# The router of an expert layer: the weights become the loaded operand, and the logits are turned back

## The chip, the cores and the metric

The kernel runs on one core of a Trainium2 chip. The metric is the device time of one execution in microseconds (us). Before the change it is 2746.99 us, the median of three runs that lie between 2742.33 and 2747.55 us.

A core has engines that each work through a queue of their own in order and meet only at semaphores: TensorE (PE: matmuls and transposes), VectorE (DVE), ScalarE (ACT), GpSimd (POOL) and SyncE (SP, which here only starts DMAs). A matmul on PE has two operands: one of them is loaded into the array first (the profile shows the loads as an engine of its own, PEld), and the columns of the other are then moved through. A matmul of 32-bit floats appears in the trace as two instructions; they are called halves below.

## The reference, cut to what matters

The program is two layers of a graph network over 6250 nodes with 256 features. Each layer has a graph stage, an attention stage and a stage of experts. The change is in the router (gate) of the first layer's experts, which stands between that layer's attention and its experts:

```
xn = (x - mean(x)) / sqrt(var(x) + eps)          # each node's 256 features
gate_logits = xn @ gate_w + gate_b               # 256 features -> 16 experts
topk_vals, topk_idx = top_k(gate_logits, 2)
topk_w = softmax(topk_vals)
moe = sum over the two chosen experts e of topk_w[e] * (relu(xn @ w1[e] + b1[e]) @ w2[e] + b2[e])
```

The kernel runs only the chosen experts. So behind the logits and the choice it must also rank the tokens of each expert and write, for every expert, the list of its tokens; the experts then fetch their rows by these lists.

## The kernel before, in words

The nodes are padded to T = 49 tiles of P = 128 rows, and the gate takes them in C = 7 chunks of CT = 7 tiles. `E` is 16, and the 256 features are KB = 2 blocks of 128. All of it is in the method `gate`, which writes each engine's queue in a function of its own; no scheduler moves anything, so the order in the text is the order on the engine, and only semaphores (`wait_ge`) hold an engine back. `after(engine, sem, n)` is a wait that is left out for n below 1.

For a tile, the steps are these. DVE takes its statistics (`sums`, L1426, and `moments`, L1432). For the seven tiles of a chunk at once ACT takes the square root of the variances (`root`, L1387), and DVE the reciprocal and the shift (`scales`, L1437 and L1439). ACT writes the normalised tile to XN (`apply`, L1391). PE transposes its two blocks into the PSUM bank `turned`, in two halves (`turn`, L1646); ACT copies the bank to the SBUF buffer `xxt` (`copy_xxt`, L1396); and PE multiplies (`gate`, L1654): the turned tile, 128 by 128 for each block, is the loaded operand, the 16 columns of `gate_w` move through it, and 128 rows of 16 logits come out in the bank `logit_ps`, four halves a tile. `turned` and `xxt` have two buffers each, taken by the tile's parity.

From here on DVE works by chunks: it adds the bias to the logits of seven tiles (`bias`, L1449), finds the two largest with their first positions (`best` to `choose`), notes which experts were taken (`take`, L1484, and `carry`, L1490). PE counts with eight small matmuls how many earlier tokens chose the same expert (`rank`, L1661 to L1664), DVE reads that (`own`, L1496) and, a chunk later, writes tables of marks (`mark`, L1531).

DVE's queue is a loop over the chunks c, from 1 on, whose passes mix four chunks: the statistics of chunk c, the choice for chunk c-2, the ranks of chunk c-3 and the marks of chunk c-4. A pass begins with the statistics of one tile, `bias(c-2)` and `own(c-3)`, and ends with `scales(c)` and `carry(c-2)`. ACT's queue has for each chunk its `root`, the normalisation of its first tile, then by turns one normalisation and the copy of the tile before, and at its end the copy of the chunk's last tile. PE's queue has for each chunk c the ranks of chunk c-2, and then by turns the turning of a tile and the gate of the tile before, with the chunk's last gate at its end. So in these two queues all tiles of a chunk are finished before anything of the next chunk is begun.

Behind the last chunk DVE alone reads the sums, POOL and ACT have little or nothing to do, the lists are built, and the expert stage begins when they are written. SP loads the first experts' weights and stores the normalised rows beside all this.

Of the kernel before, what the change touches and what calls it, by code (L numbers as in the profile page):

```python
# [24 lines left out]
P = 128  # L25
D = 256
KB = D // P
N_NODES = 6250
T = -(-N_NODES // P)
# [9 lines left out]
E = 16  # L39
# [19 lines left out]
def after(eng, sem, n):  # L59

    if isinstance(n, int) and n <= 0:
        return
    eng.wait_ge(sem, n)
# [184 lines left out]
class Kernel:  # L248
# [1038 lines left out]
    def gate(self):  # L1287

        nc, io = self.nc, self.io
        X = self.X  # L1290
        XN = self.XN
        CT = 7
        C = T // CT
# [4 lines left out]
        with ExitStack() as ctx:  # L1298
# [8 lines left out]
            rs = s.sb("rs", [P, T])  # L1307
            shift = s.sb("shift", [P, T])
            xxt = [s.sb(f"xxt{i}", [P, KB, P]) for i in range(2)]
            logits = s.sb("logits", [P, CT, E])  # L1310
            less = s.sb("less", [P, CT, E])
            marked = s.sb("marked", [P, CT, E])
# [37 lines left out]
            list_bank = s.bank("list_ps")  # L1350
            list_ps = list_bank[:, 0:2 * MAX_TILES].rearrange("p (k n) -> p k n", k=2)
            column_ps = s.bank("column_ps")
            names = """consts_in stats_ready var_ready sd_ready rs_ready shift_ready xn_ready turned_ready xxt_ready logit_done ready chosen ranked counted
                placed gap_ready gap_exp chain mark_ready high_ready high_by_act high_by_dve high_used rows_out"""
            (consts_in, stats_ready, var_ready, sd_ready, rs_ready, shift_ready, xn_ready, turned_ready, xxt_ready, logit_done, ready, chosen, ranked, counted,
             placed, gap_ready, gap_exp, chain, mark_ready, high_ready, high_by_act, high_by_dve, high_used, rows_out) = [s.sem(n) for n in names.split()]
            CH = 14
            PL = 7
# [6 lines left out]
            with nc.Block() as block:  # L1365
# [18 lines left out]
                def _(act):  # L1384
# [4 lines left out]
                    def apply(t):  # L1389
                        act.wait_ge(shift_ready, t // CT + 1)  # L1390
                        nc.scalar.activation(XN[:, KVW * t:KVW * t + D], X[:, D * t:D * t + D], ACT.Identity, bias=shift[:, t:t + 1], scale=rs[:, t:t + 1]).then_inc(xn_ready, 1)  # L1391

                    def copy_xxt(t):
                        act.wait_ge(turned_ready, t + 1)
                        after(act, logit_done, t - 1)
                        nc.scalar.copy(xxt[t % 2][:, :, :], turned[t % 2][:, :, :]).then_inc(xxt_ready, 1)  # L1396

                    for c in range(C):
                        root(c)
                        apply(CT * c)  # L1400
                        for t in range(CT * c + 1, CT * c + CT):
                            apply(t)
                            copy_xxt(t - 1)
                        copy_xxt(CT * c + CT - 1)
                    act.wait_ge(gap_ready, 1)
                    nc.scalar.activation(self.gap_e[:, :], gap[:, :], ACT.Exp).then_inc(gap_exp, 1)
                    for c in by_act:
# [233 lines left out]
                def _(pe):  # L1641
# [6 lines left out]

                    def gate(t):
                        pe.wait_ge(xxt_ready, t + 1)  # L1650
                        if t % CT == 0:
                            after(pe, chosen, CH * (t // CT - 2) + 1)
                        for b in range(KB):
                            last = nc.tensor.matmul(logit_ps[t // CT % 2][:, t % CT, :], xxt[t % 2][:, b, :], gate_w[:, b, :], start=(b == 0), stop=(b == KB - 1))  # L1654
                        last.then_inc(logit_done, 1)

                    def rank(c):
                        pe.wait_ge(chosen, CH * c + 13)
# [6 lines left out]

                    pe.wait_ge(consts_in, 48)
                    pe.wait_ge(ready, 5)
                    for c in range(C):
                        if c >= 2:
                            rank(c - 2)  # L1670
                        turn(CT * c)
                        for t in range(CT * c + 1, CT * c + CT):
                            turn(t)
                            gate(t - 1)
                        gate(CT * c + CT - 1)
                    rank(C - 2)
                    rank(C - 1)
                    pe.wait_ge(chosen, CH * C)
# [1232 lines left out]
```

## Time and profile before

| what | value |
|---|---|
| median of three runs | 2746.99 us |
| profiled execution | 2745.93 us |
| its span, first to last instruction | 2744.2 us |
| granted TensorE clock, mean over the span | 0.878 |
| PE busy | 2239.6 us, 82% |
| PE weight loads busy | 1838.5 us, 67% |
| DVE busy | 1460.0 us, 53% |
| ACT busy | 828.3 us, 30% |
| POOL busy | 1617.9 us, 59% |

The shares are means over stages with different limits, so they say little of the gate. In the trace its first chunk's reciprocal begins at 1298.46 us, and DVE reads the last logits at 1364.76 us. What matters there is which engine makes another wait at each step, and this is read from stretches cut at the chunks, from the waits and from instructions in order of time. The granted clock is a share of TensorE's full speed: 1.00 is 2.4 GHz and 0.50 is 1.2 GHz, the two levels between which it switches; other values are means over a stretch with both.

### The profile page before, as it was taken

How to read it: one execution, taken by the hardware profiler on the slowest of the kernel's cores; microseconds unless marked ns; L12 is line 12 of the kernel's file. 1: busy time of each engine (PE TensorE's matmuls, PEld its weight loads, DVE VectorE, ACT ScalarE, POOL GpSimd, SP SyncE). 2: the span in 40 equal slices, each digit the busy share in tenths (PEclk: the TensorE clock that was granted, in tenths of full speed). 3: DMA queues.
4: the chain of work that ended last, by engine and by line, in shares of the span. 5: the costliest groups of instructions: out<-in, count | busy, mean ns of one | idle time of the engine just before them, and what ended most of it. 6: DMA issues, size and time to landing. Idle time of an engine off the chain costs nothing. (4 is left out here: it accounts for less than half of the span.)

```text
span 2744.2 us, 47040 instructions
## 1 busy us (share of the span) xinstructions
PE 2239.6 (82%) x12461; PEld 1838.5 (67%) x12462; DVE 1460.0 (53%) x4032; ACT 828.3 (30%) x2317; POOL 1617.9 (59%) x2089
## 2 busy tenths in 40 slices
PE   6876686777766766565889999989998999996998
PEld 5644464555545544444869999967767888885898
DVE  9754443434444454435742222259987777777211
ACT  2511221221111111111623333335553443442333
POOL 5675666666666676765036555457757666661232
PEclk9987887777778878776599999999999999997999
DMA  5232332332333333333323334323221111111121
GB/s 158 98 101 75 92 89 87 90 90 81 90 91 91 90 90 92 93 90 92 115 77 106 106 121 138 103 78 101 88 66 58 42 44 46 42 44 62 30 37 29
DMA packets 139022, 227.27 MB, mean 83 GB/s; under 512 B 26923, under 2 KB 99456, under 8 KB 138946
## 3 DMA queue, kind: packets, MB, share of 16 engines
q0 software_dynamic: 56240, 142.70, 18.7%
q1 hardware_dynamic: 81186, 82.10, 9.0%
q10 hardware_dynamic: 1520, 1.58, 0.2%
q8 instruction: 34, 0.56, 0.1%
q14 instruction: 42, 0.34, 0.0%
HBM read 174.97 MB, written 51.30 MB: 82 GB/s over the span
## 5 line engine op out<-in xcount | busy, mean ns | idle before, releaser
L945 POOL DMA_INDIRECT all_XN<-h_table,l_srcI x782 | 780.7, 998 | 375.2 <-issue 219.0
L1152 PE MATMUL gcn_acc<-all_XN,gcn_hot 128*128 128x256 f32 x796 | 259.3, 482 | 106.7 <-DMA all_XN<-h_table,l_srcI 40.5
L1152 PE MATMUL gcn_acc<-all_XN 128*128 128x256 f32 x768 | 250.3, 482 | 108.3 <-DVE all_X L1037 47.6
L1152 PEld LDWEIGHTS gcn_acc<-all_XN,gcn_hot 128*128 128x128 f32 x796 | 183.1, 241 | 166.6 <-issue 79.5
L1152 PEld LDWEIGHTS gcn_acc<-all_XN 128*128 128x128 f32 x768 | 177.0, 242 | 162.7 <-issue 70.1
L879 ACT COPY gcn_seen_sb<-gcn_seen 128x392 f32<-128x392 f32 x98 | 47.6, 486 | 592.9 <-remote 449.3
L1037 DVE SCALAR_TENSOR_TENSOR all_X<-gcn_acc,all_XN,all_X 128x256 f32 x392 | 170.8, 477 | 98.1 <-remote 70.7
L1848 ACT ACTIVATE moe_hidden<-moe_hid_ps,moe_b 128x128 f32<-128x128 f32 x420 | 131.6, 364 | 283.2 <-PE moe_hid_ps L1929 270.9
L1929 PEld LDWEIGHTS moe_hid_ps<-moe_xst,held_held 128*128 128x128 f32 x1680 | 203.8, 193 | 11.7 <-issue 7.0
L1929 PE MATMUL moe_hid_ps<-moe_xst,held_held 128*128 128x128 f32 x1680 | 207.1, 277 | 1.9 <-DVE moe_xst L1869 1.9
L1936 PE MATMUL moe_y_ps<-held_held,moe_hidden 128*128 128x256 f32 x840 | 199.4, 380 | 1.2 <-DVE moe_y L1900 0.8
L1045 DVE COPY_PREDICATED gcn_last_seen<-gcn_seen_sb,gcn_seen 128x392 f32<-128x392 int32 x98 | 57.8, 590 | 256.9 <-ACT gcn_seen_sb L879 161.2
L2535 PE MATMUL att_f_ps<-held_held 128*128 128x256 f32 x784 | 181.6, 385 | 15.3 <-ACT held_held L2403 15.3
L2525 PE MATMUL att_hid_ps<-att_xpt,held_held 128*128 128x128 f32 x1568 | 184.0, 276 | 0.0
L2525 PEld LDWEIGHTS att_hid_ps<-att_xpt,held_held 128*128 128x128 f32 x1568 | 180.2, 193 | 0.1
L2535 PEld LDWEIGHTS att_f_ps<-held_held 128*128 128x128 f32 x784 | 144.9, 190 | 42.8 <-ACT held_held L2403 23.7
L1936 PEld LDWEIGHTS moe_y_ps<-held_held,moe_hidden 128*128 128x128 f32 x840 | 151.4, 190 | 18.6 <-ACT moe_hidden L1848 1.1
L1763 POOL DMA_INDIRECT moe_ring<-rows_table,moe_row x108 | 106.0, 981 | 84.0 <-POOL moe_row L1761 66.6
L1869 DVE COPY moe_xst<-moe_turned 128x256 f32<-128x256 f32 x106 | 45.0, 425 | 149.1 <-PE moe_turned L1909 128.5
L2060 POOL DMA_INDIRECT held_held<-slots_out,all_slot x98 | 99.6, 1016 | 36.0 <-issue 23.4
L1900 DVE TENSOR_TENSOR moe_y<-moe_y_ps,moe_b 128x256 f32<-128x256 f32 x105 | 44.6, 425 | 131.0 <-PE moe_y_ps L1936 95.6
L1761 POOL COPY moe_row<-moe_listed 128x1 int32 (+1 forms) x108 | 21.0, 195 | 156.5 <-POOLq L1272 110.3
(433 smaller groups left out, 4669.9 us busy)
## 6 DMA issues: line engine op xcount, KB each, us to landing
held_held<-in_e_w SPq DMA_DIRECT2D x32, 512.0 KB
slots_out<-moe_y SPq DMA_DIRECT2D x105, 128.0 KB
all_XN<-h_table,l_srcI POOLq DMA_INDIRECT x782
all_X<-in_x SPq DMA_DIRECT2D x7, 896.0 KB, 11.2
rows_table<-all_XN SPq DMA_DIRECT2D x7, 896.0 KB, 4.1
z_table<-held_held SPq DMA_DIRECT2D x49, 128.0 KB
x_table<-all_XN SPq DMA_DIRECT2D x49, 128.0 KB, 1.7
out<-all_X SPq DMA_DIRECT2D x49, 128.0 KB, 1.7
```

Source lines behind the costliest of these rows:

```text
L879: nc.scalar.copy(seen_sb[k % 2][:, :].bitcast(F32), seen[k % NP][:, :]).then_inc(seen_copied, 1)
L945: nc.gpsimd.indirect_dma_start(msg[b][:, c, :], None, self.h_table, bass.IndirectOffsetOnAxis(self.srcI[:, GE * g + c:GE * g + c + 1], 0)) ...
L1037: nc.vector.scalar_tensor_tensor(x, acc[b % NA][:, :], scale[:, k, ds(g, 1)], x, ALU.mult, ALU.add).then_inc(added, 1)
L1045: nc.vector.copy_predicated(last_seen[:, :], seen_sb[k % 2][:, :], seen[k % NP][:, :]).then_inc(lasts_kept, 1)
L1152: last = nc.tensor.matmul(acc[b % NA][:, :], hot[b % NH][:, c, :], msg[b][:, c, :], start=(c == 0), stop=(c == n - 1))
L1763: nc.gpsimd.indirect_dma_start(ring[:, k * D:k * D + D], None, self.rows_table, bass.IndirectOffsetOnAxis(row_1[k][:, :], 0)).then_inc(lan ...
L1848: last = nc.scalar.activation(hidden[:, 2 * k + f, :], hid_ps[k][:, f, :], ACT.Relu, bias=b1[:, c:c + 1])
L1929: last = nc.tensor.matmul(hid_ps[k][:, f, :], w1[p][:, q, c:c + P], xst[:, q, :], start=(q == 0), stop=(q == KB - 1))
L1936: last = nc.tensor.matmul(y_ps[:, :], hidden[:, f, :], w2[p][:, f, :], start=(f == 0), stop=(f == FB0 - 1))
L2060: nc.gpsimd.indirect_dma_start(ys[t % 2][:, c, :], None, self.slots_out, bass.IndirectOffsetOnAxis(self.slot[:, t, c:c + 1], 0)).then_inc( ...
L2525: last = nc.tensor.matmul(hid_ps[k][:, f, :], W1[:, b, c:c + P], xpt[:, b, :], start=(b == 0), stop=(b == KB - 1))
L2535: last = nc.tensor.matmul(f_ps[:, :], hidden[:, f, :], W2[:, f, :], start=(f == 0), stop=(f == FB1 - 1))
```

## The change

The two operands of the gate's matmul trade places. The 16 columns of `gate_w` are now loaded (128 rows by 16), and the 128 columns of the turned tile move through them. The logits come out as 16 rows (experts) by 128 columns (nodes), in a corner of one of the two banks `list_ps` and `column_ps`, by the tile's parity; these banks are not used for anything else until the lists are built. ACT copies the 16 rows to SBUF (`copy_across`), and PE transposes them back (`back`) into the same place of `logit_ps` as before. From `bias` on nothing changes.

The queues change too. PE's loop no longer goes by chunks but by tiles: turn(t), gate(t-1), back(t-2), without a stop at a chunk's end, and the ranks of chunk c-2 stand behind the third step of chunk c. ACT's `root` of a chunk, its first normalisation, and then the copies of the chunk before follow one another. `logit_done`, on which DVE's `bias` waits, is now counted by `back`, and a new semaphore `across_done` by `gate`.

```
@@ -1307,6 +1307,7 @@
             rs = s.sb("rs", [P, T])
             shift = s.sb("shift", [P, T])
             xxt = [s.sb(f"xxt{i}", [P, KB, P]) for i in range(2)]
+            across_sb = [s.sb(f"across{i}", [E, P]) for i in range(2)]
             logits = s.sb("logits", [P, CT, E])
             less = s.sb("less", [P, CT, E])
             marked = s.sb("marked", [P, CT, E])
@@ -1350,9 +1351,10 @@
             list_bank = s.bank("list_ps")
             list_ps = list_bank[:, 0:2 * MAX_TILES].rearrange("p (k n) -> p k n", k=2)
             column_ps = s.bank("column_ps")
...
+            across = [bank[0:E, 0:P] for bank in (list_bank, column_ps)]
...
@@ -1392,16 +1394,28 @@
 
                     def copy_xxt(t):
                         act.wait_ge(turned_ready, t + 1)
-                        after(act, logit_done, t - 1)
+                        after(act, across_done, t - 1)
                         nc.scalar.copy(xxt[t % 2][:, :, :], turned[t % 2][:, :, :]).then_inc(xxt_ready, 1)
+
+                    def copy_across(t):
+                        if t >= 0:
+                            act.wait_ge(across_done, t + 1)
+                            after(act, logit_done, t - 1)
+                            nc.scalar.copy(across_sb[t % 2][:, :], across[t % 2]).then_inc(across_kept, 1)
 
                     for c in range(C):
                         root(c)
                         apply(CT * c)
+                        if c > 0:
+                            copy_xxt(CT * c - 1)
+                            copy_across(CT * c - 2)
                         for t in range(CT * c + 1, CT * c + CT):
                             apply(t)
                             copy_xxt(t - 1)
-                        copy_xxt(CT * c + CT - 1)
+                            copy_across(t - 2)
+                    copy_xxt(T - 1)
+                    copy_across(T - 2)
+                    copy_across(T - 1)
                     act.wait_ge(gap_ready, 1)
                     nc.scalar.activation(self.gap_e[:, :], gap[:, :], ACT.Exp).then_inc(gap_exp, 1)
                     for c in by_act:
@@ -1648,11 +1662,17 @@
 
                     def gate(t):
                         pe.wait_ge(xxt_ready, t + 1)
-                        if t % CT == 0:
-                            after(pe, chosen, CH * (t // CT - 2) + 1)
+                        after(pe, across_kept, t - 1)
                         for b in range(KB):
-                            last = nc.tensor.matmul(logit_ps[t // CT % 2][:, t % CT, :], xxt[t % 2][:, b, :], gate_w[:, b, :], start=(b == 0), stop=(b == KB - 1))
-                        last.then_inc(logit_done, 1)
+                            last = nc.tensor.matmul(across[t % 2], gate_w[:, b, :], xxt[t % 2][:, b, :], start=(b == 0), stop=(b == KB - 1))
+                        last.then_inc(across_done, 1)
+
+                    def back(t):
+                        if t >= 0:
+                            pe.wait_ge(across_kept, t + 1)
+                            if t % CT == 0:
+                                after(pe, chosen, CH * (t // CT - 2) + 1)
+                            nc.tensor.transpose(logit_ps[t // CT % 2][:, t % CT, :], across_sb[t % 2][:, :], self.ident[0:E, 0:E]).then_inc(logit_done, 1)
 
                     def rank(c):
                         pe.wait_ge(chosen, CH * c + 13)
@@ -1665,14 +1685,16 @@
 
                     pe.wait_ge(consts_in, 48)
                     pe.wait_ge(ready, 5)
-                    for c in range(C):
-                        if c >= 2:
-                            rank(c - 2)
-                        turn(CT * c)
-                        for t in range(CT * c + 1, CT * c + CT):
-                            turn(t)
+                    for t in range(T):
+                        if t % CT == 2 and t // CT >= 2:
+                            rank(t // CT - 2)
+                        turn(t)
+                        if t > 0:
                             gate(t - 1)
-                        gate(CT * c + CT - 1)
+                        back(t - 2)
+                    gate(T - 1)
+                    back(T - 2)
+                    back(T - 1)
                     rank(C - 2)
                     rank(C - 1)
                     pe.wait_ge(chosen, CH * C)
```

The order on PE at the border from chunk 2 to chunk 3 (tiles 14 to 20, then 21 on), before. Line 1646 turns a tile, line 1654 is the gate, and the row of line 1661 is the first of the eight rank matmuls, of chunk 1:

```order
L1646 MATMUL gate_turned0<-all_ident,all_XN 128x128 [waits gate_xxt_ready,gate_xn_ready]
L1646 MATMUL gate_turned0<-all_ident,all_XN 128x128
L1654 MATMUL gate_logit_ps0<-gate_gate_w,gate_xxt1 128x16 [waits gate_xxt_ready]
L1654 MATMUL gate_logit_ps0<-gate_gate_w,gate_xxt1 128x16
L1654 MATMUL gate_logit_ps0<-gate_gate_w,gate_xxt0 128x16 [waits gate_xxt_ready]
L1654 MATMUL gate_logit_ps0<-gate_gate_w,gate_xxt0 128x16
L1661 MATMUL gate_rank_ps1<-gate_taken,gate_before 128x112 [waits gate_chosen]
...
L1646 MATMUL gate_turned1<-all_ident,all_XN 128x128 [waits gate_xxt_ready,gate_xn_ready]
```

These are the turning of tile 20, the gates of tiles 19 and 20, the ranks, and the turning of tile 21, the first of the next chunk.

The same place on PE after the change, from the turning of tile 21. Line 1660 turns, line 1667 is the gate, line 1675 turns back, and line 1681 is the first rank matmul:

```order
L1660 MATMUL gate_turned1<-all_ident,all_XN 128x128 [waits gate_xxt_ready,gate_xn_ready]
L1660 MATMUL gate_turned1<-all_ident,all_XN 128x128
L1667 MATMUL gate_list_ps<-gate_xxt0,gate_gate_w 16x128 [waits gate_across_kept,gate_xxt_ready]
L1667 MATMUL gate_list_ps<-gate_xxt0,gate_gate_w 16x128
L1675 MATMUL gate_logit_ps0<-all_ident,gate_across1 128x16 [waits gate_across_kept]
L1660 MATMUL gate_turned0<-all_ident,all_XN 128x128 [waits gate_xxt_ready,gate_xn_ready]
L1660 MATMUL gate_turned0<-all_ident,all_XN 128x128
L1667 MATMUL gate_column_ps<-gate_xxt1,gate_gate_w 16x128 [waits gate_across_kept,gate_xxt_ready]
L1667 MATMUL gate_column_ps<-gate_xxt1,gate_gate_w 16x128
L1675 MATMUL gate_logit_ps0<-all_ident,gate_across0 128x16 [waits gate_across_kept]
L1681 MATMUL gate_rank_ps1<-gate_taken,gate_before 128x112 [waits gate_chosen]
```

The turnings of tiles 21 and 22 and the gate of tile 21, all of chunk 3, now stand ahead of the turning back of tile 20, the last of chunk 2, and the ranks of chunk 1 stand behind it.

The order on ACT at the same border, before. Line 1391 normalises, line 1396 copies a turned tile, line 1387 is the square root of the next chunk:

```order
L1391 ACTIVATE all_XN<-all_X,gate_shift,gate_rs 128x256 [waits gate_shift_ready]
L1396 COPY gate_xxt1<-gate_turned1 128x256 [waits gate_logit_done,gate_turned_ready]
L1396 COPY gate_xxt0<-gate_turned0 128x256 [waits gate_logit_done,gate_turned_ready]
L1387 ACTIVATE gate_sd<-gate_mv,all_small 128x7 [waits gate_var_ready]
L1391 ACTIVATE all_XN<-all_X,gate_shift,gate_rs 128x256 [waits gate_shift_ready] x2
```

And on ACT after the change. Line 1393 normalises, line 1398 copies a turned tile, line 1404 copies the 16 rows of logits, line 1389 is the square root:

```order
L1393 ACTIVATE all_XN<-all_X,gate_shift,gate_rs 128x256 [waits gate_shift_ready]
L1398 COPY gate_xxt1<-gate_turned1 128x256 [waits gate_across_done,gate_turned_ready]
L1404 COPY gate_across0<-gate_list_ps 16x128 [waits gate_logit_done,gate_across_done]
L1389 ACTIVATE gate_sd<-gate_mv,all_small 128x7 [waits gate_var_ready]
L1393 ACTIVATE all_XN<-all_X,gate_shift,gate_rs 128x256 [waits gate_shift_ready]
L1398 COPY gate_xxt0<-gate_turned0 128x256 [waits gate_across_done,gate_turned_ready]
L1404 COPY gate_across1<-gate_column_ps 16x128 [waits gate_logit_done,gate_across_done]
L1393 ACTIVATE all_XN<-all_X,gate_shift,gate_rs 128x256 [waits gate_shift_ready]
L1398 COPY gate_xxt1<-gate_turned1 128x256 [waits gate_across_done,gate_turned_ready]
L1404 COPY gate_across0<-gate_list_ps 16x128 [waits gate_logit_done,gate_across_done]
```

The copy of the last turned tile of the old chunk (the second row of line 1398) and the copies of its last two rows of logits (the second and third of line 1404) moved behind the square root of the new one.

## Rows read from the trace of the kernel before

**Rows 1.** Busy time by stretch: window, length, PE, PEld, DVE, ACT, POOL, PEclk, DMA, GB/s.

```profile
1298.46:1307.64 9.18, 7.97 (x39) 7.45 (x39) 4.43 (x19) 6.29 (x15) 0.00 (x0) 0.50 0.95 289
1307.64:1316.77 9.13, 8.92 (x44) 8.24 (x43) 5.92 (x30) 6.29 (x15) 0.00 (x0) 0.50 0.37 129
...
1335.70:1345.21 9.51, 9.13 (x51) 8.38 (x50) 9.23 (x52) 6.39 (x15) 0.00 (x0) 0.50 0.25 87
1354.72:1364.76 10.04, 9.91 (x56) 9.17 (x56) 7.18 (x38) 7.22 (x15) 0.00 (x0) 0.50 0.32 110
```

**Rows 2.** DVE's waits for the root in three chunks: us, times, longest us.

```profile
DVE gate_rs L1437 <- ACT gate_sd L1387: 3.0, 1, 3.0
...
DVE gate_rs L1437 <- ACT gate_sd L1387: 1.8, 1, 1.8
...
DVE gate_rs L1437 <- ACT gate_sd L1387: 0.2, 1, 0.2
```

**Rows 3.** One tile in order of time: start, us, engine, operation, idle before.

```profile
1359.02 0.67 PE L1646 MATMUL gate_turned<-all_ident,all_XN 128*128 128x128 f32 x2
...
1359.47 0.87 PE L1654 MATMUL gate_logit_ps<-gate_gate_w,gate_xxt 128*128 128x16 f32 x4
...
1359.72 0.37 ACT L1396 COPY gate_xxt<-gate_turned 128x256 f32<-128x256 f32 x1 [0.30 <-PE gate_turned L1646]
...
1359.99 0.60 ACT L1391 ACTIVATE all_XN<-all_X,gate_shift,gate_rs 128x256 f32<-128x256 f32 x1
...
1360.19 0.67 PE L1646 MATMUL gate_turned<-all_ident,all_XN 128*128 128x128 f32 x2
```

**Rows 4.** The end of the last chunk, in order of time.

```profile
1364.35 0.29 PEld L1661 LDWEIGHTS gate_rank_ps<-gate_taken,gate_before 128*128 128x128 bf16 x1
...
1364.76 0.28 DVE L1449 TENSOR_TENSOR gate_logits<-gate_logit_ps,gate_gate_b 128x112 f32<-128x112 f32 x1 [2.51 <-PE gate_logit_ps L1654]
...
1365.24 0.39 DVE L1496 TENSOR_TENSOR gate_own_rank<-gate_pick,gate_rank_ps 128x224 f32<-128x224 bf16 x1 [0.20 <-PE gate_rank_ps L1664]
```

**Rows 5.** The border into the fifth chunk, in order of time.

```profile
1335.70 0.20 DVE L1437 RECIPROCAL gate_rs<-gate_sd 128x7 f32<-128x7 f32 x1 [0.21 <-ACT gate_sd L1387]
...
1336.13 1.09 ACT L1391 ACTIVATE all_XN<-all_X,gate_shift,gate_rs 128x256 f32<-128x256 f32 x2 [0.47 <-DVE gate_shift L1439]
...
1336.64 0.26 DVE L1449 TENSOR_TENSOR gate_logits<-gate_logit_ps,gate_gate_b 128x112 f32<-128x112 f32 x1
...
1336.79 1.18 PE L1646 MATMUL gate_turned<-all_ident,all_XN 128*128 128x128 f32 x4 [0.38 <-ACT all_XN L1391]
1336.81 0.38 DVE L1496 TENSOR_TENSOR gate_own_rank<-gate_pick,gate_rank_ps 128x224 f32<-128x224 bf16 x1
```

**Rows 6.** The experts' matmuls (L1929) alone: length, PE, PEld, PEclk, DMA, GB/s.

```profile
1408.25:1410.39 2.14, 2.14 (x12) 2.05 (x10) 0.50 0.23 65
1424.67:1426.45 1.78, 1.78 (x16) 1.75 (x15) 1.00 0.26 78
```

**Rows 7.** PE where full and one-row matmuls follow one another, in order of time.

```profile
255.76 1.91 PE L1179 MATMUL gcn_side<-l_W,all_XN 128*128 128x256 f32 x4
257.61 0.79 PE L1180 MATMUL gcn_side<-gcn_less_max,all_ones 1*128 1x128 f32 x2
...
644.93 0.69 PE L1191 MATMUL gcn_tab<-l_W,all_ones 1*128 1x256 f32 x2
```

**Rows 8.** The clock at these two places, by stretch.

```profile
255.76:258.33 2.57, 2.57 (x7) 1.51 (x7) 2.57 (x7) 1.07 (x3) 0.00 (x0) 0.50 0.00 0
643.97:645.55 1.58, 1.58 (x7) 0.86 (x6) 0.00 (x0) 0.00 (x0) 0.95 (x1) 1.00 0.00 0
```

**Rows 9.** ACT's copies of 392 columns: count, busy us, mean ns, idle before.

```profile
L879 ACT COPY gcn_seen_sb<-gcn_seen 128x392 f32<-128x392 f32 x98 | 47.6, 486 | 592.9 <-remote 449.3
```

**Rows 10.** The clock in two stretches behind the last chunk.

```profile
1378.00:1381.00 3.00, 0.58 (x5) 0.26 (x4) 2.90 (x5) 0.00 (x0) 0.00 (x0) 0.98 0.00 0
1381.00:1384.00 3.00, 3.00 (x17) 2.13 (x16) 2.96 (x10) 1.62 (x1) 0.00 (x0) 0.50 0.00 0
```

More of the change, by code:

```diff
@@ L1352, in gate @@
             column_ps = s.bank("column_ps")
-            names = """consts_in stats_ready var_ready sd_ready rs_ready shift_ready xn_ready turned_ready xxt_ready logit_done ready chosen ranked counted
+            across = [bank[0:E, 0:P] for bank in (list_bank, column_ps)]
+            names = """consts_in stats_ready var_ready sd_ready rs_ready shift_ready xn_ready turned_ready xxt_ready across_done across_kept logit_done ready chosen ranked counted
                 placed gap_ready gap_exp chain mark_ready high_ready high_by_act high_by_dve high_used rows_out"""
-            (consts_in, stats_ready, var_ready, sd_ready, rs_ready, shift_ready, xn_ready, turned_ready, xxt_ready, logit_done, ready, chosen, ranked, counted,
+            (consts_in, stats_ready, var_ready, sd_ready, rs_ready, shift_ready, xn_ready, turned_ready, xxt_ready, across_done, across_kept, logit_done, ready, chosen, ranked, counted,
              placed, gap_ready, gap_exp, chain, mark_ready, high_ready, high_by_act, high_by_dve, high_used, rows_out) = [s.sem(n) for n in names.split()]
```

## The prediction

> **What bounds the kernel now.** I began with the table of stretches over the gate stage, cut where DVE begins the reciprocal that opens a chunk of seven tiles [rows 1]; I call these moments S0 to S6. S0 to S1 are 9.18 us, then come 9.13 twice (one of the two is shown), 9.80 between them and the next row, 9.51 twice (one shown) and 10.04 from S6 to DVE's last read of the logits. S0 to that read is 1364.76 - 1298.46 = 66.30 us. The granted clock is 0.50, the 1.2 GHz level, throughout. Then DVE's waits [rows 2] split the chunks. Between S1 and S3 DVE waits for ACT's square root, which sits in ACT's queue behind the copies that PE paces: PE, at a steady 1.17 us a tile (1359.02 to 1360.19) [rows 3], sets those chunks. From S3 to S6 that wait is 0.2 us: DVE itself is full, 9.23 of 9.51 us. In the last stretch DVE waits 2.51 us for logits [rows 4]. After it everything is one chain, and POOL, PE and ACT stand still for its result, so a microsecond at the last read is a microsecond of the program. Third, the border between two chunks, in order of time [rows 5]: behind ACT's square root the reciprocal at 1335.70 (S), first normalised tile on ACT from 1336.13, its turning on PE 1336.79, DVE's read of the old chunk's logits 1336.64 and of its ranks 1336.81. Both are there when DVE comes: all seven gates and the rank matmuls were issued before the new chunk's first turn.
>
> **The change part by part.**
>
> *PE's matmuls.* 196 matmul halves of 16 columns behind loads of 128 go, 196 of 128 columns behind loads of 16 come. A half with 128 columns costs 0.214 us at 1.2 GHz and 0.111 at 2.4 (2.14 us for ten halves, by their ten loads, and 1.78 for sixteen) [rows 6]. Four of them: 0.86 or 0.44. The old tile spends 0.72 on its four (1359.47 to 1360.19), so at the low clock the swap saves nothing.
>
> *PE's turning back.* 49 transposes of 16 rows, 16 columns: 0.03 us or 0.01 of streaming. What costs is the change of shape: full array, 16 columns, 16 rows, full again, three changes a tile. The trace has one-row matmuls between full ones [rows 7, 8]. At the low clock four full ones take 1.85 us from 255.76 to 257.61 where eight times 0.214 make 1.71: 0.14 for going in. The two one-row halves take 0.72, to the next full matmul at 258.33, where 0.43 would do: another 0.29. At the high clock two one-row halves of 256 columns take 0.62, from 644.93 to the next full one at 645.55, for 0.44. I take 0.14 or 0.09 for each change. No row has 16 columns: below, the change to them could be free (0); above, each narrow half could pay like the one-row pair (0.15 each, 0.6 a tile). I keep 0.14, the nearest row, and both ends for the range.
>
> A tile on PE is then 0.46 (two turns, 1359.02 to 1359.47) + 0.86 + 0.42 + 0.03 = 1.77 us at the low clock, 0.23 + 0.44 + 0.27 + 0.01 = 0.95 at the high one.
>
> *ACT's copy.* A copy of 256 columns lasts 0.37 us and frees ACT after 0.27 (1359.72 to 1359.99) [rows 3]; one of 392 lasts 0.486 [rows 9]. So a column is 0.84 ns, and 128 columns last 0.27 and hold ACT 0.16. An ACT tile is 0.49 (two normalisations in 1.09, the second 0.60 long) + 0.27 + 0.16 = 0.92, below PE's. It hides.
>
> *The new order at the border.* This is the term that decides. Logits now come two tiles late: tile 20, the last of chunk 2, is turned back behind turn(22) and gate(21). Those need tiles 21 and 22 normalised, and these need S3. The square root stands ahead of them in ACT's queue. So DVE, right after S, waits at the logits for two tiles of the next chunk, and everything queued behind it on DVE (ranks, marks, the next chunk's statistics) waits too. Worked from S with the distances of [rows 5]: turn(21) starts at 1.09.
>
> At the low clock: turn(21) to 1.55; gate(20) 0.14 + 0.86 to 2.55; back(19) 0.31 to 2.86; turn(22) to 3.32; gate(21) to 4.32; back(20) to 4.49; 0.2 until a result is seen (a turn pair of 0.45 is 0.67 long), 4.7. DVE would come at 0.94: a wait of 3.8. The rank matmuls now stand behind back(20); from their load to DVE's read are 0.89 us [rows 4], so ranks are read at 4.49 + 0.14 + 0.89 = 5.5, where 1.11 stands now. Border: 4.4 us.
>
> At the high clock: turn(21) to 1.32, gate(20) from 1.34 (its copy) to 1.87, back to 2.06, turn(22) to 2.29, gate(21) to 2.83, back(20) to 2.93, seen at 3.1: a wait of 2.2, and with the ranks at 3.6, 2.5.
>
> *The clock.* The granted clock is 0.50 all through the old stage, although PE shows nearly 10 of 10 us busy, and 1.00 in the stretch of wide matmuls [rows 1, 6]. The new tile streams six wide halves, 1.28 of 1.77 us, so I expect it to rise within the first chunk. It falls too: with PE at 0.58 of 3 us, the next stretch ran at 0.50 [rows 10]. From S4 on DVE sets chunks of nearly 14 us, PE has some 9 to 10 us of work in each and stands 4 idle: I expect the low clock at those borders and the high one in the middle of a chunk. The Trainium skill (TensorE: Matmul & The Clock Gate, Part 4: PE-mode transpose) says that transposes do not count as PE work for the clock. By that rule the tile is half idle to the clock and the first rival comes in; the old stage, with two turns in each tile and 0.50 throughout, bears it out as far as it goes, but its other matmuls were 16 columns wide, so it does not decide.
>
> *The sum*, S to S, in us (before; high clock; low clock; mine):
> - S0 to S1: 9.18; 7.1; 10.6; 9.5 (low for half of it)
> - S1 to S2: 9.13; 8.5; 12.4; 8.5. DVE needs 9.13 less 2.8 of its 3.0 wait, 6.3, plus 2.2; the low figure is seven PE tiles
> - S2 to S3: 9.13; 9.8; 12.4; 10.0 (DVE 7.3, its wait of 1.8 down to 0.2, plus 2.5)
> - S3 to S4: 9.80; 12.1; 14.0; 12.5 (9.6 + border)
> - S4 to S5 and S5 to S6, each: 9.51; 12.0; 13.9; 13.9
> - S6 to the last read: 10.04; 10.0; 15.8; 13.3 (DVE 7.5 + border, or PE's first turn 1.1, seven tiles and 2.3 for the last gate, copy and turning back)
>
> Sums: 66.3; 71.5; 93.0; 81.6. So +15.3 us. Nothing takes it back later: the tail is DVE's chain, and the expert stage starts from its list. The profiled execution was 2745.93 us (span 2744.2), 1.06 under the median of 2746.99; 2745.93 + 15.3 + 1.06 gives 2762.3, and I say 2762.
>
> **The rivals.**
> 1. The clock never rises in this stage: +26.7, 2774 with the same 1.06. For it: the old stage's 0.50 under a busy PE, and that a third of the new tile is shape changes. Against: the density of wide halves.
> 2. It rises in the first chunk and stays: +5.2, 2752. For it: PE and ACT then need only 7 us a chunk. Against: that very slack, with DVE at 12 us, leaves PE idle 5 us in each chunk, and [rows 10] show a fall after less.
> 3. Faster. Place: DVE's read of the logits after S. If turning back costs so little, and PE at the high clock runs so near to ACT, that the border price b is small, the PE-paced chunks shorten: S0 to S3 by 2.1 + 1.5 + 1.5, the last stretch by 1.0, at b = 0 a gain of 6, 2741. Three full DVE chunks pay 3b and the two before them part of it, so it turns to a loss from b = 1.5 on. Against: even at the high clock two normalisations, a copy and two gates stand in line after S, 2.2 us.
> 4. The change does nothing: at the low clock a wide half costs what a narrow one did. It would need the border to hide as well, and DVE shows 0.2 us of slack there. I fold it into the chance of no change.
>
> **How the numbers follow.** My forecast 0.62, rival 1 0.20, rival 2 0.11, rival 3 0.04, rival 4 0.03. The shape price moves the forecast: free changes take 4 us off, the upper end adds about 5, so its own range is 2757 to 2768. With rivals 1 and 2 the range is 2751 to 2774. A difference under 0.2% (5.5 us) cannot be told from none here: 2741.5 to 2752.5 is "same". Faster is rival 3, 0.04; same is rival 4 and most of rival 2, 0.11; slower is the rest, 0.85.
>
> **What would show it.** Right: DVE waits of 2 to 4 us for logits and 0.4 to 0.6 for ranks at every border, which stand at 0.2 or nothing now; S to S of 12 to 14 us from S3 on; ACT's wait for the turns gone from mid-chunk; a granted clock that changes within the stage. Wrong: borders under 1.5 us; chunks that stay at 9.5; a clock of 1.00 throughout (then rival 2) or 0.50 throughout (rival 1); a PE tile far from 1.77 or 0.95, which would mis-size the shape price.

## The result, and the profile after

The median of ten runs is 2759.35 us (2751.31 to 2765.93) against 2745.61 us of ten runs before: a ratio of 1.0049, 95% interval 1.0037 to 1.0061, or 13.7 us slower. The forecast was 2762, with 2751 to 2774 around it.

The span of the profiled execution grew by only 9.5 us (2753.7 against 2744.2), and this shows why one should compare the stage and not the span. S0, the first reciprocal, came at 1291.99, 6.5 us earlier than before [rows 1], behind stages that the change doesn't touch. From S0 to the last read of the logits it took 83.37 us instead of 66.30: 17.1 more. From that read to the end it took 1378.4 us, 1.1 less. The stage after, cut at S0 to S6 and the last read as [rows 1] are (length, then PE, PEld, DVE, ACT and POOL, PEclk, DMA, GB/s):

```profile
1291.99:1302.85 10.86, 9.64 (x38) 4.88 (x38) 4.43 (x20) 7.08 (x19) 0.00 (x0) 0.50 0.84 252
1302.85:1312.68 9.83, 9.70 (x56) 5.35 (x54) 5.91 (x29) 7.58 (x22) 0.00 (x0) 0.84 0.29 98
1312.68:1322.54 9.86, 7.81 (x57) 4.73 (x57) 7.15 (x38) 7.39 (x22) 0.00 (x0) 1.00 0.36 123
1322.54:1336.32 13.78, 12.69 (x56) 6.51 (x56) 9.42 (x51) 7.97 (x22) 0.00 (x0) 0.52 0.21 72
1336.32:1350.11 13.79, 13.09 (x58) 6.70 (x57) 9.42 (x51) 7.97 (x22) 0.00 (x0) 0.50 0.20 69
1350.11:1362.25 12.14, 8.19 (x59) 4.91 (x58) 9.43 (x51) 7.40 (x22) 0.00 (x0) 0.92 0.29 102
1362.25:1375.36 13.11, 11.83 (x66) 6.58 (x67) 7.24 (x39) 8.61 (x25) 0.00 (x0) 0.67 0.14 47
```

DVE's work in a chunk is nearly what it was (9.42 against 9.23 us in a full one), but it is now spread over 12 to 14 us. DVE's waits say where the rest goes (the sum in us, how many, the longest): the first two rows are of the fifth chunk (low clock), the row behind the last "..." is of the sixth (high clock at its border):

```profile
DVE gate_logits L1463 <- PE gate_logit_ps L1675: 3.8, 1, 3.8
...
DVE gate_own_rank L1510 <- PE gate_rank_ps L1684: 0.3, 1, 0.3
...
DVE gate_logits L1463 <- PE gate_logit_ps L1675: 2.3, 1, 2.3
```

And the border in order of time, which answers to [rows 5]. The new chunk's reciprocal and the turnings of its first two tiles now come ahead of DVE's read of the old chunk's logits, 4.80 us behind S instead of 0.94; the ranks, which on PE stand behind the second step of the new chunk (not the third), are read at 5.39 instead of 1.11:

```profile
1336.32 0.20 DVE L1451 RECIPROCAL gate_rs<-gate_sd 128x7 f32<-128x7 f32 x1 [0.21 <-ACT gate_sd L1389]
...
1337.41 0.69 PE L1660 MATMUL gate_turned<-all_ident,all_XN 128*128 128x128 f32 x2 [0.70 <-ACT all_XN L1393]
...
1339.21 0.69 PE L1660 MATMUL gate_turned<-all_ident,all_XN 128*128 128x128 f32 x2
...
1341.12 0.27 DVE L1463 TENSOR_TENSOR gate_logits<-gate_logit_ps,gate_gate_b 128x112 f32<-128x112 f32 x1 [3.77 <-PE gate_logit_ps L1675]
...
1341.71 0.39 DVE L1510 TENSOR_TENSOR gate_own_rank<-gate_pick,gate_rank_ps 128x224 f32<-128x224 bf16 x1 [0.32 <-PE gate_rank_ps L1684]
```

A tile on PE, which answers to [rows 3], in the chunk at the low clock and then in one at the high clock. From a turn to the next are 1.80 us and 1.07 us:

```profile
1343.22 0.69 PE L1660 MATMUL gate_turned<-all_ident,all_XN 128*128 128x128 f32 x2
1343.84 1.04 PE L1667 MATMUL gate_list_ps<-gate_xxt,gate_gate_w 128*16 128x128 f32 x4
1344.81 0.28 PE L1675 MATMUL gate_logit_ps<-all_ident,gate_across 16*128 16x16 f32 x1
1345.02 0.69 PE L1660 MATMUL gate_turned<-all_ident,all_XN 128*128 128x128 f32 x2
...
1317.24 0.44 PE L1660 MATMUL gate_turned<-all_ident,all_XN 128*128 128x128 f32 x2
1317.60 0.61 PE L1667 MATMUL gate_list_ps<-gate_xxt,gate_gate_w 128*16 128x128 f32 x4
1318.14 0.23 PE L1675 MATMUL gate_logit_ps<-all_ident,gate_across 16*128 16x16 f32 x1
1318.31 0.33 PE L1660 MATMUL gate_turned<-all_ident,all_XN 128*128 128x128 f32 x1
```

### The profile page after: what moved, and what is told of

It reads as the page before. It is cut to its first block and busy times, and to the rows that moved or that the text cites. A ratio compares the mean times of both kernels' runs of the same rounds, so it can differ in the third digit from the quotient of the medians.

```text
span 2753.7 us, 47281 instructions
## 1 busy us (share of the span) xinstructions
PE 2248.1 (82%) x12510; PEld 1816.8 (66%) x12511; DVE 1461.3 (53%) x4032; ACT 836.0 (30%) x2366; POOL 1615.3 (59%) x2089
## 5 line engine op out<-in xcount | busy, mean ns | idle before, releaser
L1152 PE MATMUL gcn_acc<-all_XN 128*128 128x256 f32 x768 | 239.0, 465 | 108.2 <-DMA all_XN<-h_table,l_srcI 42.5
L1152 PEld LDWEIGHTS gcn_acc<-all_XN 128*128 128x128 f32 x768 | 169.8, 232 | 160.3 <-issue 84.3
L2557 PE MATMUL att_f_ps<-held_held 128*128 128x256 f32 x784 | 181.5, 384 | 15.3 <-ACT held_held L2425 15.3
L1785 POOL DMA_INDIRECT moe_ring<-rows_table,moe_row x108 | 105.7, 978 | 84.0 <-POOL moe_row L1783 72.9
```

The costliest lines, as they stand in the source:

```text
L1152: last = nc.tensor.matmul(acc[b % NA][:, :], hot[b % NH][:, c, :], msg[b][:, c, :], start=(c == 0), stop=(c == n - 1))
L1785: nc.gpsimd.indirect_dma_start(ring[:, k * D:k * D + D], None, self.rows_table, bass.IndirectOffsetOnAxis(row_1[k][:, :], 0)).then_inc(lan ...
L2557: last = nc.tensor.matmul(f_ps[:, :], hidden[:, f, :], W2[:, f, :], start=(f == 0), stop=(f == FB1 - 1))
```

## The experiments

Theory 1: the border order costs, since DVE must wait for two tiles of the next chunk. Theory 2: the tile on PE costs, 1.80 us against 1.17 at the low clock, and the border is a side effect. Executions of one kernel differ by up to 40 us in these series, and S0 lies between 1291.99 and 1321.47 us in the profiles, so the verdicts rest on the stage (S0 to the last read of the logits); the ratio of times, over all the runs, stands beside it. A stage is that of one profile. Where a kernel has two they agree within 0.7 us; before has one only.

| kernel | stage, us | ratio to before, 95% interval |
|---|---|---|
| before | 66.30 | 1 |
| the change; again (c_after) | 83.37; 83.98 | 1.0049 (1.0037 to 1.0061); 1.0076 (1.0050 to 1.0101) |
| e1_lag_only | 70.29 | 0.9991 (0.9969 to 1.0013) |
| e2_drained; e2_again | 72.61; 72.90 | 1.0064 (1.0034 to 1.0095); one run, 2745.33 us against a median of 2743.80 |
| e3_late_bias | 75.43 | 1.0030 (1.0010 to 1.0050) |
| e4_warm_before | 70.97 | 1.0006 (0.9984 to 1.0028) |
| e5_late_bias_held | 67.10 | 0.9999 (0.9979 to 1.0019) |
| e6_before_held; e6_again | 61.34; 61.52 | 0.9989 (0.9969 to 1.0009); 1.0002 (0.9984 to 1.0019) |
| e7_padded_load | 80.76 | 1.0070 (1.0046 to 1.0093) |
| e8_after_held | 78.34 | 1.0073 (1.0047 to 1.0100) |
| e9_drained_held | 64.87 | 1.0001 (0.9978 to 1.0025) |

**The change again,** with nothing edited.

> The changed kernel again, beside the others. Both theories: waits for logits of 3.6 to 3.8 us at borders with the low clock and 2.3 with the high one, chunks of 12 to 14 us from S3 on, S0 to the last read 78 to 90 us, depending on which chunks get the high clock; 1.003 to 1.007 of before. If the stage came out under 72 us, the 17 us that the first profile showed would be an accident of its clock.

The stage was 83.98 us, so the first profile was no accident, though the clock fell on other chunks. The time rose by about 21 us, a little over the 1.007 expected here and more than the 15 us forecast. Its sixth stretch, S5 to S6, in three cuts (the border, the middle, the end, where PE has nothing):

```profile
1368.00:1370.00 2.00, 2.00 (x9) 1.04 (x8) 0.00 (x0) 1.22 (x4) 0.00 (x0) 0.50 0.00 0
...
1374.00:1376.00 2.00, 2.00 (x15) 1.23 (x14) 2.00 (x14) 1.88 (x6) 0.00 (x0) 1.00 0.00 0
...
1378.00:1379.68 1.68, 0.00 (x0) 0.00 (x0) 1.48 (x8) 0.30 (x1) 0.00 (x0) 0.84 0.66 224
```

The clock is low at the border, high in the middle, and falls again where PE stands. That chunk took 13.80 us at a mean clock of 0.75, as long as the fifth of the first profile at 0.50 (13.79): where DVE sets the chunk, the clock at the border is what counts.

**The lag without the swap.** Kernel before, with the change's order at the border:

```
-                        copy_xxt(CT * c + CT - 1)
+                        if c > 0: copy_xxt(CT * c - 1)      # behind root(c), apply(CT * c)
...
+                    for t in range(T):
+                        if t % CT == 1 and t // CT >= 2: rank(t // CT - 2)
+                        turn(t)
+                        if t > 0: gate(t - 1)
```

> The kernel before with its own operands (turned tile loaded, 16 weight columns moved), but with the queues of the change at a chunk's border: PE goes turn(t), gate(t-1) without a stop, the ranks stand behind the second step of the next chunk, and ACT's root and first normalisation stand ahead of the copy of the old chunk's last tile. Logits come one tile late. Theory 1 (the border order costs, because DVE stands at the logits): from S, the turn is at 1.09 to 1.55, the late gate to 2.27, seen at 2.5; DVE waits 1.5 us at bias and 0.4 at the ranks, so 2.0 us more in each chunk that DVE sets: S3 to S6 at 11.3 to 11.9 instead of 9.5 to 9.8; the PE-paced chunks before and the last stretch within 0.5 of before. Sum +5 to +7 us (ratio 1.002). Theory 2 (only the longer tile on PE costs): PE's tile is still 1.17 us, so no difference, 0 to +1 us.

DVE waits 1.5 us for the logits, and the three full chunks take 11.37 us each, for 9.80, 9.51 and 9.51 before:

```profile
DVE gate_logits L1451 <- PE gate_logit_ps L1656: 1.5, 1, 1.5
...
1358.23:1369.60 11.37, 8.81 (x50) 8.70 (x50) 9.43 (x52) 6.39 (x15) 0.00 (x0) 0.50 0.23 82
```

That is theory 1's number. The sum is only +4.0, under the +5 to +7 expected, since the early chunks got shorter (8.01 and 8.29 for 9.18 and 9.13), where within 0.5 us had been expected. PE no longer stops at their ends, which is a likely reason and not tested. The times do not show the 4 us: their interval ends at 1.0013, 3.6 us.

**The swap without the lag.** The change, with copies, gate and turning back of a chunk's last tiles ahead of the next root and turn:

```
...
+                            if t - 2 >= CT * c: back(t - 2)
+                        gate(CT * c + CT - 1)
+                        back(CT * c + CT - 2)
+                        back(CT * c + CT - 1)
```

> The changed kernel with the old border: the last copies, the last gate and the last two turnings back of a chunk stand ahead of the next root on ACT and of the next turn on PE, and the ranks at the chunk's start. Theory 1 (the lag at the border is the cost): DVE's waits for logits go to nothing, S to S comes to 9.5 to 10.5, the time is within 5 us of before, some 10 us faster than the change. Theory 2 (the pace of PE at the low clock is the cost, 1.80 us a tile): S to S is 1.09 + 12.6 + 0.6 = 14.3 us in chunks at the low clock and 9.5 to 9.8 in chunks at the high one; as PE stands idle 2 to 3 us at each border, more chunks are at the low clock; time +15 to +35 us against before, no faster than the change.

> e2_drained again, for a second profile, because its times lay between 2757 and 2797 us while the profiled execution was near the low end. Theory: its chunks are 10.4 us while the clock comes back soon behind a border and 14.3 where it stays at 0.50; another execution shows chunks of 12 to 14.5 us and a stage of 75 to 100. If the stage is again 72 to 74 and every chunk 9.5 to 10.5, the spread comes from elsewhere.

```profile
1319.90:1330.33 10.43, 9.15 (x51) 4.98 (x51) 5.80 (x30) 7.73 (x22) 0.00 (x0) 0.84 0.26 91
...
1340.72:1350.23 9.51, 8.33 (x62) 4.93 (x62) 9.23 (x51) 7.55 (x22) 0.00 (x0) 1.00 0.33 115
```

At the borders no wait for logits is left, and 11 of the 17 us are gone in both profiles: theory 1. Theory 2's 14.3 us a chunk did not come, because the clock came back soon behind each border (0.84 in the mean). I had expected it to stay low in more chunks. By its times the first series speaks for theory 2: its median is 15.5 us over before, and theory 1 had it within 5. These times (2757 to 2797 us) are wider than two stages of 72.6 and 72.9 explain. The four longest runs also have the lowest granted clocks over the whole program, 0.862 to 0.871, against 0.874 to 0.883 in the six shortest; where in the program that was, no trace shows, so slower chunks in those executions are not ruled out. The series at a held clock, below, decides between the theories without this one.

**The lag kept, its wait filled.** The change, with DVE's seven `sums` and `moments` of a pass ahead of `bias` and `own`:

```
+                        for j in range(CT):
+                            sums(c, j)
+                            if j > 0: moments(c, j - 1)
+                        moments(c, CT - 1)
                         bias(f)
                         own(g)
...
```

> The changed kernel with DVE's queue in another order: in each pass the seven tiles' statistics come first (4.1 us), then bias, ranks, choice and marks. PE and ACT as in the change. Theory 1: the logits of the last tile are there 3.1 (high clock) to 4.7 us (low) after S and DVE now comes at 5.0, so the waits of 2.3 to 3.8 us fall under 0.5; S to S comes to DVE's own 9.5 to 9.8; time within 5 us of before. Theory 2: at the low clock PE's seven tiles, ranks and its idle start still make 13.1 to 13.8 us a chunk, so the stall turns up as a wait for the root at the end of the pass; only chunks at the high clock gain 2 to 3 us; time +5 to +15 against before.

Each theory held at one level of the clock. At the high one the wait is gone and the chunk is DVE's (first row). At the low one logits are still 1.3 to 1.9 us late and the chunk is PE's (second row):

```profile
1345.51:1355.24 9.73, 8.51 (x63) 5.09 (x62) 9.50 (x51) 7.30 (x22) 0.00 (x0) 1.00 0.42 144
1355.24:1367.92 12.68, 11.60 (x52) 6.08 (x52) 9.69 (x53) 7.88 (x22) 0.00 (x0) 0.54 0.15 52
```

My 4.1 us for the statistics added up durations that overlap; from start to start they take 0.39 us a tile, 2.8 in all. The time is 9.3 us over before by the medians, in theory 2's range.

**Before, with a higher clock.** Filling matmuls that nothing reads:

```
+                    self.busy(list_bank, 24)
...
+                            self.busy(list_bank, 2)         # between turn(t) and gate(t - 1)
```

> The kernel before with matmuls that compute nothing needed: 24 of 512 columns (bf16, ones) on PE while it waits for the gate's inputs, and two more in each tile between turn and gate. Theory (the old stage is at 0.50 because its matmuls move so few columns; with wide ones the clock rises): granted clock 1.00 from the first chunk on, a tile of 0.65 + 0.43 = 1.08 us on PE instead of 1.17, so the PE-paced chunks S0 to S3 and the last stretch lose 0.5 to 2 us each, the DVE-bound ones stay at 9.5 to 9.8; sum -3 to -8 us (0.997 to 0.999). Rival (the clock stays low, for transposes, loads and short matmuls don't raise it): a tile is 1.17 + 0.86 = 2.03 us, chunks 14 to 15 us, +30 us.

```profile
1335.49:1343.39 7.90, 7.63 (x65) 6.33 (x64) 6.96 (x37) 6.19 (x15) 0.00 (x0) 1.00 0.35 119
...
1362.42:1375.47 13.05, 12.26 (x54) 9.36 (x53) 9.23 (x52) 6.29 (x15) 0.00 (x0) 0.53 0.21 74
```

The second to the fifth chunk came as expected. The first took 11.01 us, since the 24 filling matmuls ran until 1320.98, 3.2 us past the time when its first turn could have begun. Behind the fifth the clock fell, and with filled tiles at the low clock the next chunk took 13 us. There PE had stood 0.88 us ahead of the ranks and 0.79 behind them (last two rows). But it had stood just as long at the border before (first two rows), and there the clock stayed at 1.00:

```profile
1352.75 0.22 PE L1661 MATMUL gate_rank_ps<-gate_taken,gate_before 128*128 128x112 bf16 x1 [0.88 <-DVE gate_taken L1484]
...
1353.99 0.82 PE L1646 MATMUL gate_turned<-all_ident,all_XN 128*128 128x128 f32 x3 [0.79 <-ACT all_XN L1391]
...
1362.26 0.22 PE L1661 MATMUL gate_rank_ps<-gate_taken,gate_before 128*128 128x112 bf16 x1 [0.88 <-DVE gate_taken L1484]
...
1363.51 1.18 PE L1646 MATMUL gate_turned<-all_ident,all_XN 128*128 128x128 f32 x4 [0.79 <-ACT all_XN L1391]
```

So such pieces of standing do not by themselves settle whether the clock falls.

**The same, also filled at the borders** (11 ahead of the stage, two on each side of the ranks).

> The kernel before with matmuls of 512 columns (bf16, ones) that compute nothing needed: 11 ahead of the gate's inputs, two in each tile between turn and gate, and two ahead of and two behind the ranks at each border. Theory (PE standing at the border let the clock fall in e4_warm_before): clock 1.00 to the end of the stage, chunks 7.9 to 8.2 for S1 to S3, 9.5 for S3 to S6, 9 for the last, 8 to 9 for the first: 61 to 64 us for the stage, 2 to 5 less than before; the time 0.998 to 1.000. Rival (the clock falls all the same): one or more chunks of 13 us, as in e4_warm_before, stage 68 or more.

> e6_before_held again, for its time and for a second profile: clock 1.00, stage 61 to 62 us, 5 less than before, time 0.998 to 0.999 of before. If its first profile was lucky, one chunk or more at 13 us.

```profile
1313.78:1321.97 8.19, 8.19 (x69) 6.66 (x68) 7.06 (x38) 6.17 (x15) 0.00 (x0) 1.00 0.34 115
...
1331.71:1341.23 9.52, 8.67 (x70) 6.52 (x69) 9.24 (x51) 6.30 (x15) 0.00 (x0) 1.00 0.29 105
...
1350.75:1359.28 8.53, 8.11 (x70) 6.45 (x68) 7.16 (x39) 6.84 (x15) 0.00 (x0) 1.00 0.19 68
```

The clock holds to the end, with PE's pieces of standing at the borders down to 0.44 us or less, and the stage is 5 us shorter than before in both profiles. It is the shortest stage of all. Some 3 us against e4 are the first chunk's, where less filling runs ahead of it. Two series of twelve runs don't show the 5 us in the time: both intervals hold 1, and the second one's lower end is 4.4 us.

**The change at a held clock**, filled with matmuls of 256 columns ahead of each turn, and 22 ahead of the stage: alone (e8), with the late bias (e5), and with the drained border (e9, filled at the borders only).

```
+                        after(pe, xxt_ready, t - 1)
+                        if t > 0: fill(t, 2 if t % CT else 4)      # e9: 0 and 6
                         pe.wait_ge(xn_ready, t + 1)
-                        after(pe, xxt_ready, t - 1)
...
```

> The changed kernel with only the filling matmuls of e5_late_bias_held (22 before the inputs, two ahead of each turn, four ahead of a chunk's first) and DVE's order as in the change. It takes the 17 us apart. Theory 1 at a held clock: the border still costs, DVE waits 2.3 to 2.9 us for logits at each border (the old 2.3 and the fill ahead of two turns), S3 to S6 at 12.0 to 12.6 us each, the stage 72 to 77 us: so of some 17 us the lag is 6 to 10 and the low clock the rest. Theory 2 (the pace of PE at the low clock is nearly all of it): at a held clock the stage comes to 66 to 69, as with the late bias.

> The change with DVE's statistics first (as e3_late_bias), and with matmuls of 256 columns (bf16, ones) that compute nothing needed: 22 before the gate's inputs, two ahead of each turn and four ahead of a chunk's first, to hold the clock. Theory (lag and low clock together are all the cost): granted clock 1.00 through the stage, no wait for logits over 0.5 us, S to S at DVE's own 8 to 9.8, S0 to the last read 62 to 68 us, time -4 to +2 us against before. Rival (transposes and changes of shape keep the clock low even so, or the late order has a cost of its own): chunks at 14 us or more at the low clock, the stage at 85 or more.

> The drained border of e2_drained with six filling matmuls of 256 columns ahead of each chunk's first turn and 22 before the inputs: the swapped operands without the lag and without PE standing still. If lag and clock are all: clock 1.00, no wait for logits, S to S 9.5 to 10 us where DVE sets it and 1.09 + 7 times 1.07 + 0.6 = 9.2 to 9.8 in the early chunks; stage 66 to 69 us, as before the change, so the swap itself, at the high clock, buys nothing: DVE sets the chunks from S3 on, and a tile of 1.07 us against 1.17 is given back to the drain. If the fill does not hold the clock: 0.84 and 10.4 a chunk as in e2_drained, 72 to 73 us.

One full chunk each, of e8 (with its wait for logits), e5 and e9:

```profile
1334.38:1346.68 12.30, 9.42 (x73) 6.03 (x73) 9.43 (x52) 7.65 (x22) 0.00 (x0) 1.00 0.22 75
...
DVE gate_logits L1463 <- PE gate_logit_ps L1682: 2.5, 1, 2.5
```

```profile
1340.14:1350.05 9.91, 9.43 (x75) 6.04 (x74) 9.59 (x52) 7.56 (x22) 0.00 (x0) 1.00 0.27 94
```

```profile
1341.80:1351.32 9.52, 8.79 (x67) 5.28 (x66) 9.24 (x52) 7.58 (x22) 0.00 (x0) 1.00 0.28 99
```

With the clock at 1.00 the lag still makes 12.30 us of a chunk that takes 9.9 with its wait filled and 9.5 without the lag, by a wait of 2.5 us at the logits. In e8 the fill did not hold to the end: the clock fell behind the fifth chunk (0.88 in the next, 13.77 us), so its sum is 1.3 over the expected range, and the 11.2 to 13.5 us that it stands over e5 and e9 are more than the 6 to 10 expected of the lag. e5 and e9 are near before or under it; e5 still waits 2.8 us at its last border, where no statistics are left to fill the wait. The times go the same way: e8 is over before by at least 0.47%, and e5 and e9 are not to be told from it (at most 0.25%).

**The price of a change of shape.** The change, with the loaded operand padded from 16 to 128 columns with zeros:

```
-            gate_w = s.sb("gate_w", [P, KB, E])
+            gate_w = s.sb("gate_w", [P, KB, P])
...
```

> The changed kernel with the gate's loaded operand widened from 16 to 128 columns (112 of them zeros), so that the gate's matmuls have the full shape; ACT still copies 16 rows and the turning back is still 16 rows by 16 columns. Theory (a change of the array's shape is paid each time): of the tile of 1.80 us at the low clock, the 0.19 between turn and gate go, 1.6 us; a chunk at the low clock stays near 13.5, since the lag moves only by two such terms. Rival (the time between turn and gate is that of any change of operand, or a load of 128 columns takes as long as the shape): the tile stays 1.75 to 1.85 us or gets longer.

```profile
1339.40 0.69 PE L1663 MATMUL gate_turned<-all_ident,all_XN 128*128 128x128 f32 x2 [3.85 <-ACT all_XN L1395]
1339.88 1.06 PE L1670 MATMUL gate_column_ps<-gate_xxt,gate_gate_w 128*128 128x128 f32 x4
1340.87 0.28 PE L1678 MATMUL gate_logit_ps<-all_ident,gate_across 16*128 16x16 f32 x1
1341.09 0.69 PE L1663 MATMUL gate_turned<-all_ident,all_XN 128*128 128x128 f32 x2
...
1346.15 0.44 PE L1663 MATMUL gate_turned<-all_ident,all_XN 128*128 128x128 f32 x2
1346.43 0.61 PE L1670 MATMUL gate_column_ps<-gate_xxt,gate_gate_w 128*128 128x128 f32 x4
...
1347.13 0.44 PE L1663 MATMUL gate_turned<-all_ident,all_XN 128*128 128x128 f32 x2
```

From turn to gate are 0.48 us instead of 0.62 at the low clock, as the first change of shape is gone, and a tile takes 1.69 instead of 1.80. I had given the whole 0.19 between turn and gate to the shape; 0.11 of the tile is what came off, net of what the wider load may cost. At the high clock (behind the "...") a tile takes 0.98 instead of 1.07, and 0.28 instead of 0.36 lie between turn and gate. The border's wait fell by about 0.23 (bias 4.57 us behind S instead of 4.80), two such tiles' worth.

## Why the prediction was right

*The border*, the term that was to decide, did. The forecast was a wait of 3.8 us at the low clock and 2.2 at the high one; it is 3.77 and 2.3. The ranks were to be read at 5.5 and 3.6; it is 5.39 and 3.73. Taking the lag away takes 11 of 17 us (72.6 and 72.9 against 83.4 and 84.0), with the clock mostly held 11.2 to 13.5 (67.1 and 64.9 against 78.3); and adding half of it to the old operands costs 1.6 to 1.9 us in each full chunk. Of the other signs named, ACT's wait for turned tiles did go (16.6 us before, 2.1 after, though it waits 13.7 for the gates instead), and DVE's wait for the ranks, put at 0.4 to 0.6, was 0.3 or less.

*The rest* is the swap and its clock: with the drained border 6.3 to 6.6 us over before. The new operands do raise the clock by themselves (0.84 to 1.00 from the second chunk on when drained, 0.50 before). But it is low again for a time behind most borders, where a tile takes 1.80, and this costs more than the shorter tile at the high clock (1.07 for 1.17) gives back: the second drained chunk takes 10.43 us, 9.06 with the clock held (e9), and 9.13 before. At a held clock the drained swap is 1.4 under before, and still 3.4 to 3.5 over the old operands with similar help (64.87 against 61.52 and 61.34; e9 is filled at the borders only, e6 in each tile too). So in no pair of runs here does the swap gain over the old operands at the same level.

*The tile at the low clock* was put at 1.77 and is 1.80. At the high clock 0.95 was too little: 1.07. The three changes of shape were taken at 0.09 each; from the rows above, from turn to gate are 0.36 us for 0.22 of columns, from gate to turning back 0.54 for 0.44, and from there to the next turn 0.17 for 0.01, so 0.40 instead of 0.27. The first change was sized right: e7_padded_load takes off 0.09, and the other 0.05 between turn and gate stay without a change of shape. The way back from 16 rows costs nearly twice what was taken. At the low clock the prediction's terms make these changes 0.42 of 1.77, a quarter of the tile and not the third that rival 1 was given. The Trainium skill (TensorEngine Tiling (Array Packing), Key Properties) says that a change of the tiling mode drains TensorE. No trace here shows whether a load of 16 columns is such a change; what e7_padded_load shows is the price, 0.11 us a tile at the low clock and 0.09 at the high one.

*The clock* did what was said in kind, not in place. In c_after it is low at the border and high in the middle of a chunk; in the first profile, from S3 on, two whole chunks were low (0.52 and 0.50) and one nearly all high (0.92). There it rose only in the second chunk (0.50, then 0.84), not in the middle of the first, which took 10.86 us for 9.5; in c_after that chunk had 0.66 and took 9.28. Rival 1 (never rises) and rival 2 (rises and stays) both fell: the stretches of the change run from 0.50 to 1.00; which of a tile's matmuls raise it, no run here separates. It is luck that the chunks' errors of up to 2 us cancel to 83.4 against 81.6.

*The sum*: +15.3 in the stage forecast, 17.1 and 17.7 measured, and 13.7 and about 21 in the time, where the other stages' spread is of the size of the difference. *Rival 3* (faster) needed a border under 1.5 us; it is 2.6 even at the high clock (the ranks at 3.73 instead of 1.11).

## What to carry to other kernels

Before taking a step apart into a longer pipeline, look where another engine reads its result: a lag of two tiles is free in the middle of a chunk and costs two tiles of the next one where a chunk ends and a serial engine waits for its last element. Drain the pipeline there, or give the waiting engine other work first. Then ask which clock the stretch runs at: swapping operands so that wide columns replace loads saved nothing here at either level, and what shortened this stage was filling matmuls, in the tiles and at the borders, that kept the clock high. Filling the tiles alone did not hold it to the end (e4_warm_before); the borders alone were not tried on the old operands.

## What the runs showed of the hardware

The granted clock changed within single chunks. In e4_warm_before it came down behind a border where PE had stood for 0.88 and 0.79 us around the ranks, and stayed at 1.00 behind the border before, which had the same two pieces. With the borders filled too, and no piece there over 0.44 us, it stayed at 1.00 to the end of the stage in two profiles (e6_before_held, e6_again). The turning back, a transpose that loads 16 rows of 128 and moves 16 columns, has 0.03 us of columns at the low clock; beyond them it costs PE 0.29 us at the low clock and 0.26 at the high one, before and behind it together: a price that hardly follows the clock.
